# Decoder layer on one core: scores and logits over three rotating PSUM banks, other banks for two transposes, and a new table of slots

**Profiler page.** One profiled execution on the slowest core, in us unless ns is written; L12 is line 12 of the kernel. 1 busy time (PEld: TensorE's weight loads), 2 busy tenths in 40 slices (PEclk: granted clock), 3 DMA queues, 4 the chain that ended last, 5 costly groups with the idle time before them and its releaser, 6 DMA issues.

```text
span 739.9 us, 15220 instructions
## 1 busy us (share of the span) xinstructions
PE 671.4 (91%) x5442; PEld 487.7 (66%) x5442; DVE 545.6 (74%) x1249; ACT 395.5 (53%) x748; POOL 520.9 (70%) x616
## 2 busy tenths in 40 slices
PE   3583899999999999999999999999999999999982
PEld 1161567767677777777676767777777767667651
DVE  5438579696978787786869787877868596867662
ACT  2141454657473747556564737475565647374642
POOL 7106457788787878787887878787878878765552
PEclk9997699999999999999999999999999999999995
DMA  5863442625334344435253444444352523302000
GB/s 149 225 175 135 138 151 87 202 85 182 101 117 165 124 158 123 159 103 200 86 196 92 131 145 124 159 135 146 111 194 88 202 79 95 115 18 115 14 6 24
DMA packets 57706, 93.49 MB, mean 126 GB/s; under 512 B 5400, under 2 KB 45208, under 8 KB 55576
## 3 DMA queue, kind: packets, MB, share of 16 engines
q1 hardware_dynamic: 57632, 92.53, 38.6%
HBM read 74.95 MB, written 17.04 MB: 124 GB/s over the span
## 4 chain that ended last, share of the span: by engine, by line
PE 60%; DVE 21%; issue 6%; POOL 5%; ACT 4%; DMA 3%; SPq 1%; DVEq 0%; ACTq 0%; POOLq 0%
PE ps_at L925 7%; PE ps_hid L852 6%; PE ps_moe L863 6%; PE ps_moe L866 6%; PE ps_hid L854 5%; PE ps_hid L853 5%; PE ps_moe L864 5%; DVE hid L772 4%; PE ps_score L908 4%; DVE smax L705 3%; PE ps_score L888 3%; DVE hid_l L752 3%; DVE o_tok L722 3%; POOL hid_l L460 2%; PE ps_pf L974 2%
## 5 line engine op out<-in xcount | busy, mean ns | idle before, releaser
L580 ACT ACTIVATE hid_h<-hid 128x512 fp32r<-128x512 f32 x256 | 159.6, 629 | 226.4 <-DVE hid L772 223.0
L460 POOL TENSOR_TENSOR hid_l<-hid,hid_h 128x512 fp32r<-128x512 f32 x128 | 164.5, 1285 | 125.8 <-ACT hid_h L580 115.1
L772 DVE SCALAR_TENSOR_TENSOR hid<-ps_hid,gates 128x512 f32<-128x512 f32 x256 | 176.0, 687 | 67.5 <-POOL hid_l L460 42.3
L852 PE MATMUL ps_hid<-x1h,win_h 128*128 128x512 f32 x256 | 110.8, 433 | 3.0 <-DVE hid L772 2.1
L863 PE MATMUL ps_moe<-hid_h,wout_h 128*128 128x512 f32 x256 | 112.7, 440 | 0.0
L866 PE MATMUL ps_moe<-hid_l,wout_h 128*128 128x512 f32 x256 | 103.5, 404 | 3.0 <-POOL hid_l L460 1.7
L854 PE MATMUL ps_hid<-x1l,win_h 128*128 128x512 f32 x256 | 101.4, 396 | 0.0
L853 PE MATMUL ps_hid<-x1h,win_l 128*128 128x512 f32 x256 | 101.2, 395 | 0.0
L864 PE MATMUL ps_moe<-hid_h,wout_l 128*128 128x512 f32 x256 | 100.4, 392 | 0.0
L752 DVE TENSOR_TENSOR hid_l<-hid,hid_h 128x512 fp32r<-128x512 f32 x128 | 93.2, 728 | 3.4 <-PE ps_moe L866 2.0
L705 DVE TENSOR_REDUCE smax<-ps_score 128x8 f32<-128x512 f32 x128 | 84.2, 680 | 12.1 <-PE ps_score L888 11.5
(11 more groups left out here) (95 smaller groups left out, 1034.1 us busy)
## 6 DMA issues: line engine op xcount, KB each, us to landing
gates<-gate_dram SPq DMA_DIRECT2D x16, 2048.0 KB, 7.6
k_stack<-k_dram SPq DMA_DIRECT2D x16, 384.0 KB, 3.6
k_heads<-k_dram SPq DMA_DIRECT2D x64, 96.0 KB
q_stack<-q_dram SPq DMA_DIRECT2D x16, 384.0 KB, 3.4
q_heads<-q_dram SPq DMA_DIRECT2D x64, 96.0 KB
xt<-in_x_t SPq DMA_DIRECT2D x16, 256.0 KB, 3.5
k_dram<-k_parts SPq DMA_DIRECT2D x16, 256.0 KB, 2.0
q_dram<-q_parts SPq DMA_DIRECT2D x16, 256.0 KB, 2.0
```

Source lines behind the costliest of these rows:

```text
L460: nc.gpsimd.tensor_tensor(hid_l[:, c % HB, :], hid[:, c % HB, :], hid_h[:, c % HP, :].bitcast(F32), ALU.subtract).then_inc(low_odd, 1)
L580: nc.scalar.activation(hid_h[:, c % HP, :], hid[:, c % HB, :], ACT.Copy).then_inc(high_done, 1)
L772: nc.vector.scalar_tensor_tensor(out=hid[:, c % HB, :], in0=ps_hid[c % 2][:], scalar=0.0, in1=gates[:, s.eu, c // 2, :], op0=ALU.max, op1= ...
L852: nc.tensor.matmul(ps_hid[c % 2][:], win_h[:, w], x1h[:, s.eu, :], start=True, stop=False)
```

**Old kernel.**

| what | value |
|---|---|
| time, median of 3 runs | 741.63 us (740.94 to 741.91) |
| the profiled execution: its own time | 741.79 us |
| the profiled execution: span in the trace | 739.9 us |
| PE busy | 671.4 us, 91% of the span |
| DVE busy | 545.6 us, 74% |
| POOL busy | 520.9 us, 70% |
| ACT busy | 395.5 us, 53% |
| DMA | 93.49 MB, mean 126 GB/s |
| chain that ended last | PE 60%, DVE 21%, issue 6%, POOL 5%, ACT 4%, DMA 3% |

**Task.**

```
x: 128 x 64 tokens of 128 features                   # 16 heads of 8, 8 experts of 256
q, k, v = x Wq' + bq, x Wk' + bk, x Wv' + bv
p  = softmax(q k' / sqrt(8) + alibi)                 # within each group of 64 tokens
x1 = layernorm(x + (p v) Wo' + bo)
gate[token, e] = sum over 64 k of ctx * (itok == e)
x2 = layernorm(x1 + sum over e of gate[e] * (relu(x1 Win[e]') Wout[e]))
y  = layernorm(x2 + x2 W[idx] + b[idx])              # idx: one argmax over 8 operators
```

**Modification.** Scores and logits share three banks instead of two. A unit number runs through 8 logits of one block, then 8 scores, and unit n uses bank n mod 3; a piece waits for the reader of the unit three before it. This takes the bank that ps_gate had. The turned output of the experts goes to ps_at (before the weighing of the step), and the gate rows go to ps_pf, after the values have been copied out of it; what follows in ps_pf waits until the gate rows are copied. The weighing uses three regions of ps_at: tiles 0 to 2 are normalised together, then tile 3 alone. The tables of slots for all engines are set anew. The amount of matmul work is unchanged. The diff, without blank lines:

```diff
@@ -58,48 +58,62 @@
 ROWS_SLOT = 2
-PICK_AT = (0, 1, 2, 4, 6)
-PICKV_AT = (3, 3, 3)
+PICK_AT = (1, 1, 2, 5, 7)
+PICKV_AT = (2, 2, 3)
 PICKP, PICKV = 5, 3
-TREE_AT = (8, 10, 13, 13, 13)
-GATE_SLOT = 15
-SCORE_AT = (6, 6, 7, 8, 10, 10, 11, 12)
-MAX_AT = (6, 6, 8, 9, 10, 10, 12, 14)
-LOGIT_AT = (2, 2, 3, 3, 4, 4, 5, 5)
+TREE_AT = (7, 9, 9, 12, 13)
+GATE_SLOT = 14
+SCORE_AT = (5, 6, 7, 7, 9, 9, 9, 11)
+MAX_AT = (6, 7, 8, 8, 10, 10, 11, 13)
+LOGIT_AT = (2, 2, 2, 3, 3, 3, 5, 5)
 EXP_AT = (2, 2, 3, 3, 4, 4, 5, 6)
-WEIGH_AT = (3, 4, 6, 6)
-NORM_AT = (4, 6)
+WEIGH_AT = (3, 3, 5, 7)
+NORM_AT = (6, 8)
 SETUP_P = 4
 SETUP_B = 5
 SETUP_END = 30
 K_SLOT, Q_SLOT, V_SLOT = 8, 10, 1
-KL_SLOT, QL_SLOT = 9, 11
-X2_SLOT, X2T_SLOT, FFN_SLOT, SUM_SLOT, STAT_SLOT, Y_SLOT = 4, 5, 7, 7, 8, 15
-RSTD1_SLOT, X2B_SLOT, RSTD2_SLOT, RSTD0_SLOT = 2, 7, 9, 10
-VAR1_SLOT, X1_SLOT = 2, 11
-EO_FIRST = (3, 5, 11, 13)
-HIGH_LAST = (1, 9)
+KL_SLOT, QL_SLOT = 9, 12
+X2_SLOT, X2T_SLOT, FFN_SLOT, SUM_SLOT, STAT_SLOT, Y_SLOT = 4, 5, 6, 7, 7, 15
+RSTD1_SLOT, X2B_SLOT, RSTD2_SLOT, RSTD0_SLOT = 2, 4, 9, 11
+VAR1_SLOT, X1_SLOT = 3, 11
+EO_FIRST = (2, 6, 12, 13)
+HIGH_LAST = (3, 10)
 LOW_LAST = (5,)
-POOL_FIRST = (1, 11, 13)
+POOL_FIRST = (2, 14)
 OT_SLOT, WO_SLOT = 8, 9
 X1T_SLOT, X1L_SLOT = 13, 15
 SUM0_SLOT, VAR0_SLOT, VAR2_SLOT = 9, 10, 9
 KEEP_SLOT = 4
-XB_SLOT = 0
-MH_SLOT, ML_SLOT = 0, 2
+MOET_SLOT, SUM1_SLOT = 1, 2
+XB_SLOT = 2
+MH_SLOT, ML_SLOT = 0, 3
 def due_at(table, c):
     return [n for n, slot in enumerate(table) if slot == c]
+REGIONS = 3
+def logit_unit(b, j):
+    return 16 * b + j
+def score_unit(b, j):
+    return 16 * b - 8 + j
 class Step:
@@ -184,7 +198,7 @@
         ml = sb("ml", [H, BLK], F16)
         probs = sb("probs", [P, 2, H // 2, 2, L])
         vals = sb("vals", [P, 2, NT, H, VH])
-        rden = sb("rden", [P, 2, H // 2, 2])
+        rden = sb("rden", [P, REGIONS, H // 2, 2])
         o_tok = sb("o_tok", [P, NT, D])
         o_t = sb("o_t", [P, BLK])
         picked = sb("picked", [P, E, NT, K])
@@ -216,10 +230,9 @@
         ps_hid = [bank("ps_hid0"), bank("ps_hid1")]
         ps_moe = bank("ps_moe")
-        ps_score = [bank("ps_score0"), bank("ps_score1")]
+        ps_soft = [bank("ps_soft0"), bank("ps_soft1"), bank("ps_soft2")]
         ps_pf = bank("ps_pf")
         ps_at = bank("ps_at")
-        ps_gate = bank("ps_gate")
         s_first, s_rest, s_rows, s_ffw = sem("s_first"), sem("s_rest"), sem("s_rows"), sem("s_ffw")
@@ -541,7 +554,7 @@
                     act.wait_ge(gate_out, 16 * s.ab)
                 if due(NC * (s.ab - 1)):
                     act.wait_ge(hid_done, NC * (s.ab - 1))
-                nc.scalar.activation(gate_rows[:], ps_gate[0:E, :], ACT.Copy).then_inc(rows_done, 1)
+                nc.scalar.activation(gate_rows[:], ps_pf[0:E, :], ACT.Copy).then_inc(rows_done, 1)
             def exps(s, j):
@@ -549,7 +562,7 @@
                 if j % 2 == 0:
                     if due(NT * s.ab + j // 2 - 1):
                         act.wait_ge(pe_pv, NT * s.ab + j // 2 - 1)
-                nc.scalar.activation(probs[:, j // 2 % 2, :, j % 2, :], ps_score[j % 2][:].rearrange("p (m q) -> p m q", q=L),
+                nc.scalar.activation(probs[:, j // 2 % 2, :, j % 2, :], ps_soft[logit_unit(s.ab, j) % 3][:].rearrange("p (m q) -> p m q", q=L),
                                      ACT.Exp, scale=SCALE).then_inc(exp_done, 1)
             def scale_out(n, b, dst):
@@ -703,14 +716,15 @@
                     if due(b):
                         dve.wait_ge(pe_maxt, b)
                 nc.vector.tensor_reduce(smax[:, j // 2, 8 * (j % 2):8 * (j % 2) + 8],
-                                        ps_score[j % 2][:].rearrange("p (h k) -> p h k", k=L), AX.X,
+                                        ps_soft[score_unit(b, j) % 3][:].rearrange("p (h k) -> p h k", k=L), AX.X,
                                         ALU.max).then_inc(max_done, 1)
             def normalise(s, n):
-                dve.wait_ge(pe_pv, NT * s.ab + 2 * n + 2)
-                acc = ps_at[:, 0:H * VH].rearrange("p (j m b x) -> p j m b x", j=2, b=2, x=HD + 1)
-                nc.vector.reciprocal(rden[:], acc[:, :, :, :, HD]).then_inc(rden_done, 1)
+                first, tiles = REGIONS * n, (REGIONS, NT - REGIONS)[n]
+                dve.wait_ge(pe_pv, NT * s.ab + first + tiles)
+                acc = ps_at[:, 0:tiles * H // 2 * VH].rearrange("p (j m b x) -> p j m b x", j=tiles, b=2, x=HD + 1)
+                nc.vector.reciprocal(rden[:, 0:tiles], acc[:, :, :, :, HD]).then_inc(rden_done, 1)
                 if n == 0:
                     if due(s.ab):
                         dve.wait_ge(pe_ot, s.ab)
@@ -718,9 +732,9 @@
                 for h2 in range(2):
                     for b in range(2):
                         r = slice(L * h2, L * h2 + L)
-                        dst = o_tok[L * b:L * b + L, 2 * n:2 * n + 2, 64 * h2:64 * h2 + 64].rearrange("p j (m x) -> p j m x", x=HD)
+                        dst = o_tok[L * b:L * b + L, first:first + tiles, 64 * h2:64 * h2 + 64].rearrange("p j (m x) -> p j m x", x=HD)
                         last = nc.vector.tensor_tensor(dst, acc[r, :, :, b, 0:HD],
-                                                       rden[r, :, :, b].unsqueeze(3).broadcast_to([L, 2, H // 2, HD]), ALU.mult)
+                                                       rden[r, 0:tiles, :, b].unsqueeze(3).broadcast_to([L, tiles, H // 2, HD]), ALU.mult)
                 last.then_inc(otok_done, 1)
             def pick_expert(s, e):
@@ -784,11 +798,11 @@
                         dve.wait_ge(mh_done, s.ab + 1)
                         nc.vector.scalar_tensor_tensor(out=ml[:], in0=ps_pf[0:H, :], scalar=1.0 / MAXSCALE, in1=mh[:],
                                                        op0=ALU.mult, op1=ALU.subtract).then_inc(ml_done, 1)
-                    if s.finish and c == 1:
+                    if s.finish and c == SUM1_SLOT:
                         dve.wait_ge(pe_moet, s.fb + 1)
-                        nc.vector.tensor_tensor(ln_x[:, 1, :, :], ps_gate[:].rearrange("p (j d) -> p j d", d=D),
+                        nc.vector.tensor_tensor(ln_x[:, 1, :, :], ps_at[:].rearrange("p (j d) -> p j d", d=D),
                                                 x1[:, s.fu, :, :], ALU.add).then_inc(ln_sum[1], 1)
-                    if s.finish and c == 1:
+                    if s.finish and c == SUM1_SLOT:
                         stats(1, s.fb)
                     if s.fixed == -1 and c in (5, 7, 9):
                         (setup_more if c == 5 else setup_choice if c == 7 else setup_ffn)()
@@ -872,20 +886,25 @@
                     last = nc.tensor.transpose(dst[:, P * j:P * (j + 1)], src(j), ident)
                 last.then_inc(done, 1)
+            def bank_free(unit):
+                b, n = divmod(unit - 3, 16)
+                if n < 8:
+                    if due(b + 1):
+                        pe.wait_ge(exp_done, 8 * b + n + 1)
+                elif due(b + 2):
+                    pe.wait_ge(max_done, 8 * (b + 1) + n - 8 + 1)
             def score(b, par, j):
                 if j == 0:
                     pe.wait_ge(kheads_in, 16 * HG * (b + 1))
                     pe.wait_ge(qstack_in, 16 * (b + 1))
-                if j < 2:
-                    if due(8 * b - 1 + j):
-                        pe.wait_ge(exp_done, 8 * b - 1 + j)
-                else:
-                    pe.wait_ge(max_done, 8 * b + j - 1)
+                bank_free(score_unit(b, j))
                 for g in (2 * (j % 2), 2 * (j % 2) + 1):
                     for h in range(2):
                         tok = slice(P * (j // 2) + L * h, P * (j // 2) + L * h + L)
-                        last = nc.tensor.matmul(ps_score[j % 2][L * h:L * h + L, 256 * (g % 2):256 * (g % 2) + 256],
+                        last = nc.tensor.matmul(ps_soft[score_unit(b, j) % 3][L * h:L * h + L, 256 * (g % 2):256 * (g % 2) + 256],
                                                 q_stack[0:ROWS, par, g, tok], k_heads[0:ROWS, g, :, tok],
                                                 start=True, stop=True)
                 last.then_inc(pe_score, 1)
@@ -898,14 +917,11 @@
                     pe.wait_ge(kstack_in, 16 * (s.ab + 1))
                     if isinstance(s.ab, int) and s.ab == 0:
                         pe.wait_ge(s_alibi, 32)
-                if j < 2:
-                    pe.wait_ge(max_done, 8 * s.ab + 7 + j)
-                else:
-                    pe.wait_ge(exp_done, 8 * s.ab + j - 1)
+                bank_free(logit_unit(s.ab, j))
                 for g in (2 * (j % 2), 2 * (j % 2) + 1):
                     for b in range(2):
                         tok = slice(P * (j // 2) + L * b, P * (j // 2) + L * b + L)
-                        last = nc.tensor.matmul(ps_score[j % 2][L * b:L * b + L, 256 * (g % 2):256 * (g % 2) + 256],
+                        last = nc.tensor.matmul(ps_soft[logit_unit(s.ab, j) % 3][L * b:L * b + L, 256 * (g % 2):256 * (g % 2) + 256],
```

(37 more changed lines are left out.)

**Effect.** Run time went down by 2.6%.

The changed kernel takes 721.30 us (median of 4 runs, 719.99 to 724.57) where the kernel before takes 741.49 us: 0.9735 of it, 95% interval 0.9698 to 0.9771. That is 20.2 us less.

The account below looks back on a forecast made before the run. The prediction took PE to set the pace: 0.96 us a step from switches and 0.3 from the last weighing, 15 x 1.26 = 19 us, less 5 us for new waits, gives 741.6 - 14 = about 728 us, range 716 to 741.

Parts of the forecast that it names:

- PE sets the pace, so the change can help only by what it takes out of PE's own row: Steady stretch: PE busy 40.73 of 41 us, DVE and POOL about 8 us to spare; matmuls unchanged, so only PE's row counts.
- The wait at the last weighing: Last weighing, in the last exponential's slot, takes 1.14 us against 0.89 undisturbed; a slot later saves 0.3 us a step.
- The switches: PE between expert and attention matmuls: 0.12 us to enter, 0.20 to leave; three fewer at 0.32 us save 0.96 a step.
- the sum: Whole kernel: 15 steps x 1.26 us = 19 us gained, 5 us given back, 741.6 - 14 = about 728 us.
- The 5 us given back for new waits: Loss from ps_pf's strict order and the three-tile normalisation meeting the maxima and last sum on DVE: 5 us.
- The chain through ps_pf: Values, gate rows, turned x2 in strict order; PE standing 1.5 us a step would give about 745 us; slower, chance 0.14.
- The term of the weighing: Moving the last weighing a slot behind the last exponential: 0.3 us a step gained, with the wait.

**Why the prediction was right in time and direction, and where its account failed.**

**The main cause.** A step of this kernel is as long as the longest of the paths through it, of which three mattered: PE's own row of work with its switches, PE's row with VectorE's work around the last weighing in place of a part, and PE's row with GpSimd's (POOL's) work in slots 7 to 14 in place of a part. The change shortened all three, and no single one of the edits tried brought more than 8 of the 20 us. The last weighing and its normalisation moved alone gave 732.6 us; scores gathered into fewer slots alone gave 738.8; the first sum of the gate tree moved alone gave 739.9; the first two together gave 735.1; all three together 725.2, with a step of 39.30 us against 40.56 before and 39.38 in the changed kernel. Putting only the gate tree of the changed kernel back into its old slots gave 738.4 us instead of 721.3.

| kernel | time, us | median step, us |
|---|---|---|
| before | 741.5 | 40.56 |
| gate tree earlier | 739.9 | 40.58 |
| scores gathered | 738.8 | 40.30 |
| last weighing later | 732.6 | 39.91 |
| weighing later and scores gathered | 735.1 | 40.10 |
| weighing, scores and gate tree | 725.2 | 39.30 |
| the change | 721.3 | 39.38 |
| the change, two switches put back | 724.9 | 39.58 |
| the change, gate tree put back | 738.4 | 40.63 |

**The step that failed: "PE sets the pace, so the change can help only by what it takes out of PE's own row", because PE was busy 40.73 of 41 us and the other engines had 8 us to spare.** The busy share does not show who sets the pace. In the kernel before, the chain of a step has 30.3 us of PE and 7.6 of VectorE; only with the last weighing moved is it PE alone, in eleven of twelve steps. In the changed kernel with the gate tree put back, PE is still busy 39.99 of 40.63 us, but the chain has 1.6 us of PE and 16.5 and 15.2 of VectorE and GpSimd, each busy only 33 us: their spare time lies in the wrong place, for GpSimd 2.83 us ahead of a row with a single short pause. The prediction had not looked at the gate tree at all; its sum would have come to the same 728 us for that kernel, which took 738.4. That the change also moved the tree was luck for the forecast.

The Trainium skill, page Perfetto Trace Analysis, section Identifying the Most-Contended Engine, calls the busy share of matmuls a poor measure of how close a kernel is to its limit; the trace agrees, with 0.62 us of added busy time for the same matmuls. The same section takes the engine with the highest occupancy for the limiting one, TensorE being judged by other measures. That leaves VectorE, busy for 82% of that step (33.41 of 40.63), and GpSimd for 81% (32.92), and the chain does go over both; but in the faster changed kernel both are busy for 84%, so the share does not tell which operation to move.

**The wait at the last weighing: mechanism right, size half.** 0.3 us a step was forecast from the weighing's own rows (1.14 instead of 0.89 us); with the weighing and its normalisation moved alone the step fell by 0.65 us and the time by 8.0 us. VectorE stood 2.36 us a step at that point, and the wait came back to PE again at the key projection. How much of it is the wait, and how much the normalisation taken out of VectorE's row ahead of the key projection, is not shown.

**The switches: priced right, but not free to be spent.** 0.32 us each, three a step, were forecast. Three of the kernels have a step that the chain gives to PE alone, or nearly, in at least ten of twelve steps. In them PE goes back to the experts nine times a step (last weighing later), eight times (the change, two switches put back) and seven times (weighing, scores and gate tree), and the step is 39.91, 39.58 and 39.30 us: 0.31 us for each return. Where another path holds the step, the same switches bring less: two fewer gave 0.26 us a step in the kernel before, and made the step 0.19 us longer on top of the later weighing, where GpSimd's row held it. So the 14 us that the sum put on them hold only with the gate tree's move, which the sum did not contain.

**The 5 us given back for new waits: about right.** PE's visible waits in the changed kernel are 2.8 us, over the steps, for the transposes of the weighed result, which wait for VectorE's normalisation. The chain says more. The changed kernel has six returns a step; by 0.31 us each, PE alone would need about 38.99 us (an estimate from the three steps above). It takes 39.38, and in nine of twelve steps the chain goes over VectorE (14.1 us) and GpSimd (4.4 us). That is 0.39 us a step, or about 5 us over 13 steps. The chain through ps_pf, feared as the way to a slower kernel, does not show among PE's waits in these steps.

**Why the sum came out near.** It forecast 15 steps at 1.26 us less 5 us, 14 us. Measured are 20.2 us, and 16.4 us between the two profiled executions over 13 steps (1.26 us a step on the mean; the median step fell by 1.18). By the runs a step gained 0.65 us at the weighing and, by the estimate above, 0.92 at three switches, and gave back 0.39. The term of the weighing was sized at half; the others held, on a condition that the sum did not name, the gate tree's move.

**The third bank.** With the tables of the change and two banks the kernel took 818.4 us, so these tables need it. But other tables with two banks reach the same step (39.30 us), so the gain itself does not come from the bank. Whether the 4 us between 721.3 and 725.2 us are the bank's is not settled: the intervals of the two ratios (0.9698 to 0.9771 and 0.9758 to 0.9808) overlap, and the spans of the two profiled executions are 722.7 us (the slowest of its four) and 721.7 us (the fastest of its four). What the other moved pieces (ps_at for the turned result, the three-tile normalisation, the other slots of POOL) bring by themselves was not tried.

**What to carry to other kernels.**

In a software pipeline, look for the engine that works almost without a pause between a wait for another engine and the moment at which PE waits for it, however low its share of busy time; then move something out of that row into the pause ahead of it. Give each consumer on an in-order engine a slot's distance from its producer: a wait there is passed on to everything behind it. When one limit hides another, single edits show little (here 0.0, 0.26 and 0.65 us a step) and only the combination shows what each is worth, so test edits together and by putting one back, not only one at a time.

**What the runs showed of the hardware.**

A switch between matmuls of 128 columns and matmuls of 64 columns keeps the weight load from running ahead. The timeline of PE and its weight loads (PEld) in the kernel before, around one score group:

```profile
320.18 0.19 PEld L866 LDWEIGHTS ps_moe<-hid_l,wout_h 128*128 128x128 f32 x1
320.40 0.39 PE L866 MATMUL ps_moe<-hid_l,wout_h 128*128 128x512 f32 x1
320.72 0.14 PEld L888 LDWEIGHTS ps_score<-k_heads,q_stack 96*64 96x64 f16 x4 [0.35 <-issue]
320.72 0.41 PE L888 MATMUL ps_score<-k_heads,q_stack 96*64 96x256 f16 x4
321.06 0.19 PEld L852 LDWEIGHTS ps_hid<-x1h,win_h 128*128 128x128 f32 x1 [0.20 <-issue]
321.06 0.50 PE L852 MATMUL ps_hid<-x1h,win_h 128*128 128x512 f32 x1
321.39 0.39 PE L853 MATMUL ps_hid<-x1h,win_l 128*128 128x512 f32 x1
```

Among expert matmuls the load starts 0.22 us ahead of its matmul (320.18 and 320.40). At both ends of the score group it starts with its matmul (320.72, 321.06), and the three distances from start to start around the group are 0.32, 0.34 and 0.33 us. Without a switch the first and the last would be 0.23 us, as among expert matmuls, and the middle one 0.22, by the groups of eight and of four score matmuls (0.56 and 0.34 us): each is about 0.1 us longer, 0.3 us for the group. It is not the number format of the scores: the weighing, whose weights are float32 of 128*64, has the same longer matmul behind it. The chain of the kernel before, behind the weighing that starts at 337.27 us:

```profile
338.16 0.43 PE ps_hid L852
```

The Trainium skill, page TensorEngine Tiling (Array Packing), section Key Properties, states that changing the tiling mode drains the engine; the rows agree, at about 0.3 us for a group. It gives no price.

The granted clock of the fill seems to have mattered little. Two windows of the profiled execution after (length, busy times, clock, DMA share, GB/s):

```profile
40.00:60.00 20.00, 15.37 (x182) 11.67 (x182) 6.94 (x13) 9.65 (x19) 6.24 (x8) 0.50 0.80 251
60.00:80.00 20.00, 8.29 (x35) 4.87 (x35) 17.49 (x45) 3.62 (x7) 10.97 (x16) 0.50 0.24 72
```

The clock stands at its lower level, 1.2 GHz (0.50), in both, where the kernel before had 1.00 and 0.62. The first mark of the steps came 0.5 us earlier all the same (127.70 and 128.23): PE is busy for 15.37 and 8.29 of the 20 us here, so it has time to spare. Nor do the four executions of the changed kernel show an order: 719.99 and 720.12 us at a mean clock of 0.952, 722.48 at 0.985, 724.57 at 0.947.
